# Five of twelve double blocks by Strassen's seven half products, in an aggregation with split fp32 operands

### What does this kernel compute?

```python
# x: 4096 x 512, adj: 4096 x 4096, weight: 512 x 512, bias: 512, all float32
support = x @ weight
output = adj @ support + bias
y = x + output
result = (y - mean(y)) / sqrt(var(y) + 1e-5)      # over the 512 features of a row
```

### What does the change do?

The doubles are now of two kinds, in the order S S W S W S W S W W S S. An S is as before. A W is a 2x2 block product (two blocks of nodes by halves of 256 columns of x and adj): its seven products of 128 x 256 columns for two groups of 128 rows are made by Strassen's scheme from eight stored quarters (SEVEN_ORDER) and eight sums of quarters. VectorE makes the sums in float32, ScalarE their hi and VectorE their lo. Three of the seven add straight into quarters of agg; four are gathered in acc, joined after the last W, and added to agg per f at the end. hi and lo are now a ring of 44 quarters of 256 columns, of which an S takes 8 and a W 14. The last S alone is multiplied by f. GpSimd's residual additions wait for the last lo; agg_hi is made from the joined agg; the waits on hi and lo in the second stage are apart.

```diff
+SEVEN = "SSWSWSWSWWSS"
+KINDS = "O" * OPENING + "s" * (SINGLES - OPENING) + SEVEN
+COLUMNS = {"O": 4, "s": 4, "S": 8, "W": 14}
-PART_BLOCKS = 8
-END_PIECES = 2
+PART_QUARTERS = 44
+SUMS = 8
-WEIGHT_AFTER = 12
+WEIGHT_AFTER = 13
+SEVEN_ORDER = [(0, X, 1), (0, X, 0), (0, ADJ, 0), (1, X, 0), (1, ADJ, 0), (1, X, 1), (1, ADJ, 1), (0, ADJ, 1)]
+def homes():
+    taken, found, first = [], [], 0
+    for kind in KINDS:
+        if first + COLUMNS[kind] > PART_QUARTERS:
+            first = 0
+        behind = first + COLUMNS[kind]
+        older = [i for i, (a, z) in enumerate(taken) if a < behind and first < z]
+        taken.append((first, behind))
+        found.append((first, max(older) if older else None))
+        first = behind
+    return found
...
+        sums = sb("sums", [P, 2, SUMS, HALF])
+        joined = w_raw
+        part_products = acc[:].rearrange("p m (f c) -> p m f c", f=2)
...
         @block.sync
...
                         sp.wait_ge(lo_ready, before - OPENING + 1)
+                    if KINDS[before] == "W":
+                        sp.wait_ge(crossed_ready, SEVENTHS.index(before) + 1)
...
         @block.gpsimd
+            pool.wait_ge(lo_ready, LAST_PIECE - OPENING + 1)
...
         @block.scalar
...
-                        act.wait_ge(pieces_multiplied, piece_of(piece[1] - 1 - PART_BLOCKS) + 1)
-                    nc.scalar.activation(hi[:, part], raw[:, source], ACT.Copy).then_inc(hi_ready, 1)
+                    if HOMES[i][1] is not None:
+                        act.wait_ge(pieces_multiplied, HOMES[i][1] + 1)
+                    if kind == "W":
+                        nc.scalar.activation(quarters(hi, i, 0, 6), raw_quarters(i, 1, 7), ACT.Copy).then_inc(hi_ready, 1)
+                    else:
+                        nc.scalar.activation(quarters(hi, i, 0, COLUMNS[kind]), raw_piece(i), ACT.Copy).then_inc(hi_ready, 1)
+                if KINDS[i - 1] == "W":
+                    w = SEVENTHS.index(i - 1)
+                    act.wait_ge(differences_ready, w + 1)
+                    act.wait_ge(edges_ready, 2 * w + 2)
+                    act.wait_ge(corners_ready, w + 1)
+                    act.wait_ge(crossed_ready, w + 1)
+                    nc.scalar.activation(quarters(hi, i - 1, 6, 14), sums[:, w % 2], ACT.Copy).then_inc(sums_hi_ready, 1)
...
+            act.wait_ge(part_products_complete, 1)
+            nc.scalar.activation(joined[:, 0:2, 0:HALF], part_products[:, 0], ACT.Copy).then_inc(first_product_copied, 1)
             for f in range(FBLOCKS):
-                act.wait_ge(agg_complete, f + 1)
-                nc.scalar.activation(agg_hi[:, f], agg[:, f], ACT.Copy).then_inc(agg_hi_ready, 1)
+                act.wait_ge(joined_added, f + 1)
+                nc.scalar.activation(agg_hi[:, f], joined[:, f], ACT.Copy).then_inc(agg_hi_ready, 1)
+            act.wait_ge(residual_ready, TILES)
+            nc.scalar.activation(residual_hi[:], residual[:, LAST, HALF:FEATURES], ACT.Copy).then_inc(residual_hi_ready, 1)
...
         @block.vector
...
+                elif kind == "W":
+                    w = SEVENTHS.index(i)
+                    s = sums[:, w % 2]
+                    if w > 1:
+                        dve.wait_ge(sums_lo_ready, w - 1)
+                    dve.wait_ge(landed[i], DMA)
+                    nc.vector.tensor_tensor(s[:, 0:2], raw_quarters(i, 0, 3, 2), raw_quarters(i, 1, 8, 6),
+                                            ALU.subtract).then_inc(differences_ready, 1)
+                    nc.vector.tensor_tensor(s[:, 2:3], raw_quarters(i, 0, 1), raw_quarters(i, 5, 6),
+                                            ALU.add).then_inc(edges_ready, 1)
+                    nc.vector.tensor_tensor(s[:, 3:4], raw_quarters(i, 6, 7), raw_quarters(i, 7, 8),
+                                            ALU.subtract).then_inc(edges_ready, 1)
+                    dve.wait_ge(differences_ready, w + 1)
+                    nc.vector.tensor_tensor(s[:, 4:6], raw_quarters(i, 5, 7), s[:, 0:2], ALU.add).then_inc(corners_ready, 1)
+                    dve.wait_ge(hi_ready, i - OPENING + 1)
+                    low(quarters(lo, i, 0, 6), raw_quarters(i, 1, 7), quarters(hi, i, 0, 6)).then_inc(lo_ready, 1)
+                    dve.wait_ge(corners_ready, w + 1)
+                    nc.vector.tensor_tensor(s[:, 6:8], raw_quarters(i, 3, 5), s[:, 4:6],
+                                            ALU.subtract).then_inc(crossed_ready, 1)
...
+                if KINDS[i - 1] == "W":
+                    w = SEVENTHS.index(i - 1)
+                    dve.wait_ge(sums_hi_ready, w + 1)
+                    low(quarters(lo, i - 1, 6, 14), sums[:, w % 2], quarters(hi, i - 1, 6, 14)).then_inc(sums_lo_ready, 1)
...
+            nc.vector.tensor_tensor(lower[:, :, right_half], upper[:, :, left_half], part_products[:, 2],
+                                    ALU.add).then_inc(base_ready, 1)
+            dve.wait_ge(base_ready, 1)
+            nc.vector.tensor_tensor(upper[:, :, right_half], lower[:, :, right_half], part_products[:, 1],
+                                    ALU.subtract).then_inc(upper_right_ready, 1)
+            nc.vector.tensor_tensor(lower[:, :, left_half], lower[:, :, right_half], part_products[:, 3],
+                                    ALU.subtract).then_inc(lower_left_ready, 1)
...
+            nc.vector.tensor_tensor(lower[:, :, right_half], lower[:, :, left_half], part_products[:, 1],
+                                    ALU.subtract).then_inc(lower_right_ready, 1)
+            dve.wait_ge(lower_right_ready, 1)
+            for f in range(FBLOCKS + 1):
+                if f < FBLOCKS:
+                    dve.wait_ge(agg_complete, f + 1)
+                    nc.vector.tensor_tensor(joined[:, f], agg[:, f], joined[:, f], ALU.add).then_inc(joined_added, 1)
+                if f > 0:
+                    dve.wait_ge(agg_hi_ready, f)
+                    low(agg_lo[:, f - 1], joined[:, f - 1], agg_hi[:, f - 1]).then_inc(agg_lo_ready, 1)
...
         @block.tensor
...
+            def part_product(target, i, x, adj, opens, closes):
+                for f in range(2):
+                    last = products(target[:, f], cut(hi, i, x, f), cut(lo, i, x, f), part(hi, i, adj, adj + 1),
+                                    part(lo, i, adj, adj + 1), opens and f == 0, closes and f == 1)
                 return last
...
+            for i, kind in list(enumerate(KINDS))[OPENING:LAST_PIECE]:
                 pe.wait_ge(lo_ready, i - OPENING + 1)
+                if kind == "W":
+                    w = SEVENTHS.index(i)
+                    opens, closes = w == 0, i == LAST_SEVEN
+                    part_product(part_products[:, 0], i, 0, 1, opens, closes)
+                    part_product(agg_quarters[:, 0:2, 0], i, 2, 3, False, False)
+                    pe.wait_ge(sums_lo_ready, w + 1)
+                    part_product(part_products[:, 3], i, 6, 9, opens, closes)
+                    part_product(part_products[:, 1], i, 8, 7, opens, closes)
+                    last = part_product(part_products[:, 2], i, 10, 11, opens, closes)
+                    if closes:
+                        last.then_inc(part_products_complete, 1)
+                    part_product(agg_quarters[:, 0:2, 1], i, 12, 5, False, False)
+                    last = part_product(agg_quarters[:, 2:4, 0], i, 4, 13, False, False)
+                else:
+                    for f in range(FBLOCKS):
+                        last = aggregate(f, i)
                 last.then_inc(pieces_multiplied, 1)
+            pe.wait_ge(lo_ready, LAST_PIECE - OPENING + 1)
             for f in range(FBLOCKS):
-                for i, piece in enumerate(PIECES[MAIN_PIECES:], MAIN_PIECES):
-                    if f == 0:
-                        pe.wait_ge(lo_ready, i - OPENING + 1)
-                    last = aggregate(f, piece)
-                last.then_inc(agg_complete, 1)
+                aggregate(f, LAST_PIECE).then_inc(agg_complete, 1)
...
                 for f in range(FBLOCKS):
                     if j == 0:
+                        pe.wait_ge(agg_hi_ready, f + 1)
+                    nc.tensor.matmul(target, agg_hi[:, f, cuts[t]], w_hi[:, f, columns], start=f == 0 and j != right,
+                                     stop=False)
+                    nc.tensor.matmul(target, agg_hi[:, f, cuts[t]], w_lo[:, f, columns], start=False, stop=False)
+                    if j == 0:
                         pe.wait_ge(agg_lo_ready, f + 1)
-                    last = products(target, agg_hi[:, f, cuts[t]], agg_lo[:, f, cuts[t]], w_hi[:, f, columns],
-                                    w_lo[:, f, columns], f == 0 and j != right, f == FBLOCKS - 1)
+                    last = nc.tensor.matmul(target, agg_lo[:, f, cuts[t]], w_hi[:, f, columns], start=False,
+                                            stop=f == FBLOCKS - 1)
```

(144 more changed lines are left out.)

39 lines of the change are left out of this document (16 added, 23 removed).

### What did one profiled run look like?

How to read it: one execution, slowest core, us unless ns; L and a number is a source line. 1 busy time by engine, 2 the same in 40 slices (tenths; PEclk the granted TensorE clock), 3 DMA queues, 4 the chain that set the end, 5 groups by cost and what they waited for, 6 DMA issues and landing times.

```text
span 110.9 us, 1304 instructions; the slowest of 8 cores (110.0 to 110.9 us)
## 1 busy us (share of the span) xinstructions
PE 103.7 (94%) x466; PEld 85.4 (77%) x466; DVE 53.2 (48%) x68; ACT 39.5 (36%) x37; POOL 5.4 (5%) x8
## 2 busy tenths in 40 slices
PE   6997999999999999999999999999999999999900
PEld 4775888888888888888888888888888888888900
DVE  0417948447560887056688080707000222267970
ACT  5222177165606570246870606060000222213350
POOL 0000000000000003950000000000000000000000
PEclk9999999999999999999999999999999999999997
DMA  2989999999999999999999700000000000000225
GB/s 48 191 276 345 315 312 307 343 378 324 335 346 289 144 322 359 322 340 366 343 325 340 260 15 0 0 6 0 0 0 0 0 0 0 0 0 6 95 95 189
DMA packets 5382, 20.33 MB, mean 183 GB/s; under 512 B 512, under 2 KB 640, under 8 KB 3840
## 3 DMA queue, kind: packets, MB, share of 16 engines
q1 hardware_dynamic: 5376, 20.25, 56.8%
HBM read 19.20 MB, written 1.05 MB: 183 GB/s over the span
## 4 chain that ended last, share of the span: by engine, by line
PE 86%; DMA 6%; DVE 2%; issue 1%; SPq 1%; DVEq 0%
PE agg L377 23%; PE agg L378 23%; PE agg L379 23%; DMA raw<-operands 6%; PE acc L377 3%; PE acc L379 3%; PE acc L378 3%; PE agg L398 3%; PE agg L401 2%; PE agg L404 2%; SPq L177 1%; DVE normal L368 0%; DVE hi L264 0%; DVE std L326 0%; SPq L178 0%
## 5 line engine op out<-in xcount | busy, mean ns | idle before, releaser
L273 DVE TENSOR_TENSOR lo<-raw,hi 128x2048 fp32r<-128x2048 f32 (+1 forms) x16 | 32.5, 2029 | 28.1 <-ACT hi L224 28.0
L377 PE MATMUL agg<-hi 128*128 128x512 f32 x112 | 43.6, 389 | 0.0
L378 PE MATMUL agg<-lo,hi 128*128 128x512 f32 x112 | 43.6, 389 | 0.0
L379 PE MATMUL agg<-hi,lo 128*128 128x512 f32 x112 | 43.6, 389 | 0.0
L224 ACT ACTIVATE hi<-raw 128x2048 fp32r<-128x2048 f32 (+1 forms) x16 | 27.3, 1704 | 33.3 <-DMA raw<-operands 22.1
L379 PEld LDWEIGHTS agg<-hi,lo 128*128 128x128 f32 x112 | 21.0, 188 | 4.4
L377 PEld LDWEIGHTS agg<-hi 128*128 128x128 f32 x112 | 21.0, 188 | 4.4
L378 PEld LDWEIGHTS agg<-lo,hi 128*128 128x128 f32 x112 | 21.0, 188 | 4.3
L285 DVE TENSOR_TENSOR agg_lo<-agg,agg_hi 128x512 fp32r<-128x512 f32 x4 | 2.8, 692 | 16.1 <-ACT agg_hi L239 16.1
L239 ACT ACTIVATE agg_hi<-agg 128x512 fp32r<-128x512 f32 x4 | 2.4, 599 | 18.0 <-PE agg L379 18.0
L206 POOL TENSOR_TENSOR residual<-residual,bias_all 128x512 f32<-128x512 f32 x4 | 5.2, 1324 | 42.8 <-DMA residual<-x_rows 42.8
(11 more groups left out here) (42 smaller groups left out, 51.8 us busy)
## 6 DMA issues: line engine op xcount, KB each, us to landing
raw<-operands SPq DMA_DIRECT2D x12, 1024.0 KB, 19.7
raw<-operands SPq DMA_DIRECT2D x8, 256.0 KB, 6.7
raw<-operands SPq DMA_DIRECT2D x4, 512.0 KB, 10.2
w_raw<-weight SPq DMA_DIRECT2D x1, 1024.0 KB, 20.1
residual<-x_rows SPq DMA_DIRECT2D x1, 1024.0 KB, 24.5
out<-normal SPq DMA_DIRECT2D x4, 256.0 KB, 2.1
bias_all<-bias SPq DMA_DIRECT2D x1, 256.0 KB, 22.6
eye_raw<-identity SPq DMA_DIRECT2D x1, 64.0 KB, 22.2
```

Source lines behind the costliest of these rows:

```text
L273: nc.vector.tensor_tensor(lo[:, part], raw[:, source], hi[:, part].bitcast(FP32), ALU.subtract).then_inc(lo_ready, 1)
L377: nc.tensor.matmul(target, left_hi, right_hi, start=start, stop=False)
L378: nc.tensor.matmul(target, left_hi, right_lo, start=False, stop=False)
L379: return nc.tensor.matmul(target, left_lo, right_hi, start=False, stop=stop)
```

### How fast was the old version?

| | before |
|---|---|
| median of 3 runs | 112.84 us (112.55 to 114.48) |
| profiled execution, its own time | 112.44 us |
| its span, slowest core | 110.9 us (cores 110.0 to 110.9) |
| granted TensorE clock, mean by core | 0.984 to 0.998 |
| PE busy | 103.7 us, 94%, 466 matmuls |
| DVE busy | 53.2 us, 48% |
| ACT busy | 39.5 us, 36% |
| POOL busy | 5.4 us, 5% |
| chain that ended last | PE 86%, DMA 6%, DVE 2% |

### What happened to the run time?

Run time went up by 0.73%.

| | before | after |
|---|---|---|
| median, 20 runs of each | 112.71 us (112.30 to 114.48) | 113.89 us (112.75 to 114.96) |
| ratio | | 1.0073, 95% interval 1.0045 to 1.0101 |
| profiled execution, its own time | 112.44 us | 114.91 us |
| its span by core | 110.0 to 110.9 us | 109.4 to 113.4 us |

The changed kernel is 0.7% slower, where 1.6% faster was forecast. Executions over 1.5% longer than the fastest of their kernel count as a slow state and are left out of every ratio here, among them five of the 20 after, the profiled one too; the medians of all 20 differ by 1.0%.

What follows compares the result with a forecast made beforehand. TensorE was taken to set the pace, busy for 94% of the span. From 112.84 us, 2.25 us of saved products came off and 0.4 us of added cost went on, giving 111.0 us, range 110.3 to 112.6.

Steps and rivals of the forecast that it cites:

- the tightest place: VectorE's preparation for the fourth and fifth changed pair, back to back; room comes free when piece 14 is multiplied, near 65.7 us.
- at most a few tenths of stall: TensorE at the fourth and fifth changed pair: waiting for low sums costs at most a few tenths of a us.
- VectorE's 6.9 us a changed pair: VectorE, each changed pair: 1.8 us low part of quarters, 2.3 low part of sums, 2.8 sums; 6.9 instead of 2.3.
- The sum of the removed work: TensorE's aggregation: a pair falls from 5.44 to 4.99 us, 0.45 us less; five pairs give 2.25 us.
- The fourth changed pair: VectorE has its low sums ready near 72.2 us; TensorE asks for them near 72.6 us.
- The staggered end: At the end, column group results come every 1.36 us, needing 1.38 us of VectorE each; costs perhaps 0.1 to 0.3 us.
- The rival named for the slower side: VectorE falls behind on every changed pair, TensorE waits about 0.9 us at each, ending near 115 us; slower given 0.08.

### Why was the prediction wrong?

**The main cause of the measured outcome.** TensorE waits for up to 2.7 us for the low parts of the sums of the third changed pair (piece 14), and loses up to 1.5 us more to the lower clock behind it. VectorE started on the pair as it landed, at 49.8 to 53.9 us by core, and TensorE resumed 10.99 us after that start, on each of nine waiting cores in two executions. TensorE asks for the sums near 62 us on most cores (61.5 to 63.3), so there a landing behind about 51 us shows. With the low part of weight taken out of these 11 us the kernel took 111.0 us against 111.9 for the changed kernel on the same chip; with it made twice 115.0 us, 2.2% over before; with bias, rows of x and identity moved out of the queue ahead of that pair 110.7 us, with no wait on any core, 1.5% under before.

**The step that failed** is the choice of the tightest place, and with it the term of "at most a few tenths of stall". The forecast said that with an ordinary pair between, VectorE's 6.9 us a changed pair (and 2.3 us for the ordinary one) nearly fill the 10.4 us of two pairs, and that the tightest place is the fourth and fifth changed pair, whose room comes free when piece 14 is multiplied. It followed when buffers come free and never when data lands. For the third changed pair the buffer was free near 45 us; the data came at 50 to 54 us, on the slowest core 23.7 us after its transfer was issued, with 1.3 MB of bias, rows of x and identity ahead of it. The landing could have been read before: in the old kernel the same piece landed at 47.3 to 52.3 us, and 11 us more is up to 63.3 us. It also left out the low part of weight, 2.28 us, which the change itself moves from VectorE's idle time near 41 us to right behind piece 14; with it the sum of 9.2 us for two pairs becomes 11.5 us, over the 10.4. The stall was up to 2.7 us, and 4.2 us with the clock, instead of a few tenths.

**What held.** The sum of the removed work: 24 full slots of 0.227 us became 42 half slots of 0.119 us, 5.44 us to 5.03 us a pair on core 3 (39.48 to 44.51 us); the forecast had 4.99. VectorE's 6.9 us a changed pair came out as well (sums 2.89, low part of six quarters 1.75, of eight sums 2.28 us). Without the wait, with the loads or the low part of weight or both moved behind the last pair, the kernel took 110.6 to 111.1 us, 1.1 to 1.6% under before, where the forecast had 111.0 us and 1.6%. The fourth changed pair was tight as computed: on core 3 its low sums were ready at 72.7 us, and TensorE asked for them at 72.9, with no wait on any core (forecast: 72.2 and 72.6). The staggered end cost 0.2 us (two distances of 0.36 and 0.31 us instead of 0.23 between products from 94.69 us on), inside the 0.1 to 0.3 forecast. The rival named for the slower side, VectorE falling behind on every changed pair by 0.9 us, was right in the engine and wrong in the place: one pair, up to 2.7 us, and no wait at the other four.

**Why the slowest core makes it worse.** In the profiled execution after the change three of eight cores waited 2.3 us or more and three spanned 109.4 to 109.5 us. In the 15 executions that the ratio counts the mean span of the eight cores was 110.1 us (110.6 in the profile of before) and the slowest core spanned 111.2 to 112.8 us (110.9 before). The cores gain on average, the metric does not. The size varies likewise: the changed kernel stood at +0.7%, -0.6% and -1.3% against before in three sets of runs (+1.0%, -0.5% and -0.9% by the medians of all executions). The last two are single chips, where VectorE started on piece 14 at 47.6 to 53.1 and 48.7 to 51.6 us. In these three sets the change was slower than before only where the landings were latest. Why they were later in the first set is open: from 2 to 15 us its cores already moved 255 to 274 GB/s, against 268 to 282 in the second.

**What is not shown.** The share of the clock was read from slots, not tried. The executions that the ratio of the first set counts left no trace; that they wait as the profiled one does is inferred from their spans, and the 0.9 us that the move of the low part of weight was worth was measured on a chip in whose profile the waits were at most 1.2 us. On the chips of the kernels with the loads moved (110.7 us) and with the low part of weight made twice (115.0 us) the changed kernel itself was not run. VectorE's order was not otherwise varied: the low sums could also stand ahead of the low part of piece 15. That the loads alone, moved, speed up a kernel that waits was shown by landings and by the missing waits, not by a time beside a waiting kernel on one chip: where this was tried, the changed kernel hardly waited (0.7 and 1.2 us on two cores), and the times, 111.3 and 110.8 us, do not tell the two apart. GpSimd's held-back additions were not tested.

### What carries over to other kernels?

For each piece work out two times, when its buffer comes free and when its bytes land (issue order and all bytes ahead of it, or the landing in the trace of before), and take the later; a change that adds preparation between landing and use turns slack in the queue into a wait. Small one-off loads and one-off conversions belong where no such piece is next in line: here moving either behind the last pair left at most one wait, of 0.6 us, in any profile. Where a change moves such a step, as it did here with the low part of weight, count it in its new place. When only the slowest core counts, look at the spread of landings over the cores, not at one core.

### What did the runs show of the hardware?

- Waits of much the same length had different prices. Behind waits of 2.31, 2.42 and 2.70 us TensorE's clock fell to its lower level for about 3 us; behind 2.40 and 3.06 us in the run with the low part of weight made twice it did not, while behind 2.61 and 1.85 us in the same execution it did. The stretches behind the wait of 3.06 us, core 6:

```profile
62.00:64.00 2.00, 0.00 (x0) 1.00 0.38 160
64.00:66.00 2.00, 1.74 (x14) 1.00 0.07 25
```

And behind the wait of 1.85 us, core 5:

```profile
62.00:64.00 2.00, 0.49 (x3) 0.94 0.34 135
64.00:66.00 2.00, 2.00 (x12) 0.50 0.06 20
66.00:68.00 2.00, 2.00 (x14) 0.70 0.00 0
```

- Landings of the same transfer differ by up to 4.1 us between the cores of one execution (49.8 to 53.9 us). The cores differ while bias, rows of x and identity are in the queue: from 39 to 42 us the core with the last landing moved 146 GB/s, its DMA engines busy for 0.61 of the time, and the core with the first 339 GB/s, at 0.99. Which of the three loads does this, and why two cores are spared, is not shown.
- VectorE and ScalarE kept their durations under all of this: 2.28 to 2.30 us on VectorE and 1.90 to 1.92 us on ScalarE for 2048 columns, as means, on the slowest core of six profiles.
